# A fused convolution block on eight cores: earlier loads and statistics of the next images, small products on ScalarE

### Which function is being tuned?

```python
def _gn(v, G=32, eps=1e-5):
    g = v.reshape(B_, G, C_ // G, H_, W_)
    m = jnp.mean(g, axis=(2, 3, 4), keepdims=True)
    s = jnp.var(g, axis=(2, 3, 4), keepdims=True)
    return ((g - m) / jnp.sqrt(s + eps)).reshape(v.shape)

# x is (32, 64, 112, 112)
# layer 0: 3x3 convolution with the signs of the weights, times alpha
x = x + _L0_conv_ref(_gn(x), L0_conv_weight, L0_conv_alpha)
# layer 1: 1x1 w_in -> 8x8 patches: rfft2 * fft_filt, irfft2 -> depthwise 3x3 w_dw
#          -> gelu(first half of channels) * second half -> 1x1 w_out
x = x + _L1_conv_ref(_gn(x), w_in, w_dw, fft_filt, w_out)
```

### What does the change do?

- Three strips of the second image are loaded ahead of the first fold, as before; each further load now goes out ahead of a fold and not behind it, so the loads run one or two places earlier.
- 5 strips of the second image (3 before) have their statistics taken ahead of the first convolution; the last two follow convolutions 0 and 1. The group sums of that norm come after convolution 3 (before: 4).
- The statistics of the third image: strips 0 to 5 are taken behind convolutions 4, 5, 7, 8, 9 and 10, strip 6 in the fill; before, 0 to 3 behind convolutions 7 to 10, and 4 to 6 in one piece at the end of the fill.
- The constants `mult` and `smul` are made ahead of the first convolution (before: behind the fifth).
- The product of the mean with the signs and the shift (minus mean times scale) move from VectorE to ScalarE.
- The convolutions of the fourth image run in steps 12 to 18 (before 11 to 17), with step 11 left without one; the fourth image's statistics are taken one strip to a step.

```diff
-    CONV_FROM, CONV_STEPS = 4, 2 * STRIPS
-    NORM_FROM = CONV_FROM - 2
+    CONV_STEPS = [*range(4, 4 + STRIPS), *range(5 + STRIPS, 5 + 2 * STRIPS)]
+    NORM_STEPS = [step - 2 for step in CONV_STEPS]
-    FIRST_X1 = 3
-    GROUPX1_AFTER = STRIPS - FIRST_X1
-    GROUPX_STEP = 2
-    GROUP1_STEP = 4
+    FIRST_X1 = 5
+    GROUPX1_AFTER = STRIPS - FIRST_X1 + 1
+    X1_AHEAD = 3
+    X2_AFTER = {4: (0,), 5: (1,), 7: (2,), 8: (3,), 9: (4,), 10: (5,)}
+    GROUPX_STEPS = {NORM_STEPS[0]: 2, NORM_STEPS[STRIPS]: 3}
+    GROUP1_STEPS = {FILL_STEP + 3: 1, CONV_STEPS[STRIPS - 1] + 1: 2, CONV_STEPS[-1] + 1: 3}
     LOAD3_FROM = 2
-    STATS3 = {LOAD3_FROM + 1 + s: (s,) for s in range(STRIPS - 2)} | {LOAD3_FROM + STRIPS - 1: (STRIPS - 2, STRIPS - 1)}
+    STATS3 = {LOAD3_FROM + 1 + s: s for s in range(STRIPS)}
...
@@ SyncE
-            for s in range(FIRST_X1):
+            for s in range(X1_AHEAD):
                 load_x(1, s)
             fold_first()
-            ahead = [(1, s) for s in range(FIRST_X1, STRIPS)] + [(2, s) for s in range(STRIPS)]
+            ahead = [(1, s) for s in range(X1_AHEAD, STRIPS)] + [(2, s) for s in range(STRIPS)]
+            load_x(*ahead.pop(0))
             for at in range(FIRST, 2 * STRIPS):
+                load_x(*ahead.pop(0)) if ahead else None
                 fold(at)
-                if at - FIRST < len(ahead):
-                    load_x(*ahead[at - FIRST])
...
@@ ScalarE
+            def signs(n, layer):
+                own, ready, done = ((mvx, dve_aggx, act_signx), (mv1, dve_agg1, act_sign1))[layer]
+                act.wait_ge(ready, n + 1)
+                nc.scalar.activation(own[n][:, 2:6], c_signs[:], ACT.Copy, scale=own[n][:, 0:1]).then_inc(done, 1)
+
+            def shift(n, layer):
+                sums, rstd, nb, ready, done = ((groupx, rstdx, nbx, pool_rstdx, act_shiftx), (group1, rstd1, nb1, pool_rstd1, act_shift1))[layer]
+                act.wait_ge(ready, n + 1)
+                nc.scalar.activation(nb[n][:], sums[n][:, 5:6], ACT.Copy, scale=rstd[n][:]).then_inc(done, 1)
+                act.wait_ge(done, n + 1)
...
@@ VectorE, head
+            weights()
             for j in range(FIRST_X1):
                 stats_x(1, j)
             for j in range(STRIPS):
...
                 if j == GROUPX1_AFTER:
                     groups_x(1)
-                    shift_x(1)
-                    weights()
+                for k in X2_AFTER.get(j, ()):
+                    stats_x(2, k)
             channels_1(0)
             groups_1(0)
-            convolved(STRIPS, EARLY_BANKS[0])
-            shift_1(0)
-            stats_1(STRIPS)
-            stats_x(2, 0)
-            for j in range(1, EARLY):
+            for j in range(EARLY):
                 convolved(STRIPS + j, EARLY_BANKS[j])
                 if j + 1 < EARLY:
                     stats_1(STRIPS + j)
-                stats_x(2, j)
+                for k in X2_AFTER.get(STRIPS + j, ()):
+                    stats_x(2, k)
...
@@ VectorE, fill
                     if fill:
                         stats_1(STRIPS + FILL[0])
+                        stats_x(2, STRIPS - 1)
...
-                    if fill:
-                        for k in range(EARLY, STRIPS):
-                            stats_x(2, k)
```

More of the change, by code:

```diff
@@ L101, in shape_constants @@
     group = np.kron(np.full((BANDS, BANDS), 0.5), np.kron(np.eye(C // 2), np.full((2, 2), 0.5)))
-    signs = np.array([[(-1) ** band, (-1) ** c, (-1) ** (band + c)] for band in range(BANDS) for c in range(C)])
+    signs = np.array([[(-1) ** band, (-1) ** c, (-1) ** (band + c), -1] for band in range(BANDS) for c in range(C)])
     return {"forward": np.concatenate([basis, basis]), "pick": pick, "group": group, "signs": signs, "identity": np.concatenate([np.eye(C)] * BANDS),
@@ L186, in build @@
         c_group = sb("c_group", [128, 128])
-        c_signs = sb("c_signs", [128, 3])
+        c_signs = sb("c_signs", [128, 4])
         c_id = sb("c_id", [128, C])
@@ L223, in build @@
         bnx = sb("bnx", [128, 2 * STRIPS, 6])
-        norms = [[sb(f"norm{layer}_{n}", [128, 14]) for n in range(IMAGES)] for layer in range(2)]
+        norms = [[sb(f"norm{layer}_{n}", [128, 16]) for n in range(IMAGES)] for layer in range(2)]
         (mvx, groupx, varx, vex, rstdx, nbx), (mv1, group1, var1, ve1, rstd1, nb1) = (
-            [[norm[:, a:b] for norm in own] for a, b in ((0, 5), (5, 10), (10, 11), (11, 12), (12, 13), (13, 14))] for own in norms)
+            [[norm[:, a:b] for norm in own] for a, b in ((0, 6), (6, 12), (12, 13), (13, 14), (14, 15), (15, 16))] for own in norms)
         m_half = sb("m_half", [128, 1])
@@ L248, in build @@
         Y_LAST = {(0, 0): 2, (0, 1): 0, (1, 0): 1, (1, 1): 3, (2, 0): 2, (2, 1): 0}
-        Z_HEAD = PS[:, SLOT[3] + 1, 0:5]
-        Z_STEP = PS[:, SLOT[3], 506:511]
+        Z_HEAD = PS[:, SLOT[3] + 1, 0:6]
+        Z_STEP = PS[:, SLOT[3], 506:512]
         LAST = (IMAGES - 1, STRIPS - 1)
@@ L283, in build @@
         act_cross = sem("act_cross")
+        act_signx = sem("act_signx")
+        act_sign1 = sem("act_sign1")
+        act_shiftx = sem("act_shiftx")
+        act_shift1 = sem("act_shift1")
         dve_n32 = sem("dve_n32")
@@ L309, in build @@
         N_GROUPS = 4
-        N_GRP = 6
+        N_GRP = 5
         N_CONV = 2
@@ L394, in conv_at @@
         def conv_at(step):
-            return STRIPS + FILL[-1] + 1 + step - CONV_FROM if 0 <= step - CONV_FROM < CONV_STEPS else None
+            return 2 * STRIPS + CONV_STEPS.index(step) if step in CONV_STEPS else None
         def norm_at(step):
-            return STRIPS + FILL[-1] + 1 + step - NORM_FROM if 0 <= step - NORM_FROM < CONV_STEPS else None
+            return 2 * STRIPS + NORM_STEPS.index(step) if step in NORM_STEPS else None
         def crossed(b, third, half):
@@ L524, in image @@
                     step = n * STRIPS + t
[L525 to L528, removed]
+                    if step in GROUPX_STEPS:
+                        rstd_x(GROUPX_STEPS[step])
+                    if step in GROUP1_STEPS:
+                        rstd_1(GROUP1_STEPS[step])
                     low_nodes(b, s, 0)
@@ L549, in _ @@
         def _(act):
+            def signs(n, layer):
[7 more added lines that the diff above has]
+                act.wait_ge(done, n + 1)
             def strip32(at):
                 n, j = divmod(at, STRIPS)
-                if j == 0:
-                    act.wait_ge(dve_grpx, n * N_GRP + 6)
                 if at >= 2:
@@ L569, in normalise_patches @@
                 if s == 0:
-                    act.wait_ge(dve_grp1, n * N_GRP + 6)
+                    shift(n, 1)
                 if any_before:
@@ L659, in image @@
                         keep0(*up, 1)
+                    if step in GROUPX_STEPS:
+                        shift(GROUPX_STEPS[step], 0)
                     if norm_at(step) is not None:
@@ L676, in image @@
                         keep1(*up, 2)
-                    for at in range(4, NV):
-                        high_nodes(b, s, at)
+                    high_nodes(b, s, 4)
+                    high_nodes(b, s, 5)
+                    if step + 1 in GROUPX_STEPS:
+                        signs(GROUPX_STEPS[step + 1], 0)
+                    if step + 1 in GROUP1_STEPS:
+                        signs(GROUP1_STEPS[step + 1], 1)
+                    high_nodes(b, s, 6)
                     if front:
@@ L687, in _ @@
             nc.scalar.activation(warm[:], m_half[:], ACT.Gelu)
-            act.wait_ge(dve_grpx, N_GRP)
+            act.wait_ge(dma_groups, 16 * N_GROUPS)
+            signs(0, 0)
+            shift(0, 0)
             for at in range(FIRST):
                 strip16(at)
-            for at in range(FIRST, STRIPS + EARLY):
+            for at in range(FIRST, STRIPS):
                 strip32(at)
                 strip16(at)
+            signs(1, 0)
+            shift(1, 0)
+            for at in range(STRIPS, STRIPS + EARLY):
+                strip32(at)
+                strip16(at)
+            signs(0, 1)
             normalise_patches(0, 0, False)
@@ L724, in channels_x @@
                 dve.wait_ge(dve_bnx, n * 2 * STRIPS + 2 * STRIPS)
-                if n == 0:
-                    dve.wait_ge(dma_groups, 16 * N_GROUPS)
                 nc.vector.bn_aggr(mvx[n][:, 0:2], bnx[:].rearrange("p a b -> p (a b)")).then_inc(dve_aggx, 1)
-                dve.wait_ge(dve_aggx, 2 * n + 1)
-                nc.vector.tensor_scalar(mvx[n][:, 2:5], c_signs[:], mvx[n][:, 0:1], None, ALU.mult).then_inc(dve_aggx, 1)
             def spread(got, var, ve, sums, count, n):
@@ L744, in groups_x @@
                 spread(groupx[n], varx[n], vex[n], Z_STEP if n >= 2 else Z_HEAD, dve_grpx, n)
[L746 to L750, removed]
             def first32(j):
-                dve.wait_ge(dve_grpx, N_GRP)
+                dve.wait_ge(act_shiftx, 1)
```

(32 more changed lines are left out.)

### What did one profiled run look like?

One profiled execution on the slowest core, in us unless ns is written; L12 is line 12 of the kernel. 1 busy time (PEld: TensorE's weight loads), 2 busy tenths in 40 slices (PEclk: granted clock), 3 DMA queues, 4 the chain that ended last, 5 costly groups with the idle time before them and its releaser, 6 DMA issues. The chain is left out here.

```text
span 687.7 us, 26638 instructions; the slowest of 8 cores (681.8 to 687.7 us)
## 1 busy us (share of the span) xinstructions
PE 612.0 (89%) x11810; PEld 364.3 (53%) x11810; DVE 591.3 (86%) x803; ACT 415.3 (60%) x588; POOL 467.7 (68%) x241
## 2 busy tenths in 40 slices
PE   0296997998999998998999999998999989999995
PEld 0163654555656554555555655554566645666652
DVE  3585678899999989889988898788999988999996
ACT  0604423775767665664766756555777756777763
POOL 0414225797787777675877877576788877888884
PEclk9998899999999999999999999999999999999999
DMA  8875650221222201110111011000000000000001
GB/s 228 219 191 121 141 120 1 54 74 48 75 57 84 82 30 30 60 53 29 30 57 57 29 54 32 33 25 2 30 30 30 30 29 33 26 30 30 30 30 60
DMA packets 18154, 41.26 MB, mean 60 GB/s; under 512 B 3734, under 2 KB 10872, under 8 KB 18040
## 3 DMA queue, kind: packets, MB, share of 16 engines
q1 hardware_dynamic: 18040, 39.56, 20.8%
HBM read 13.63 MB, written 12.85 MB: 38 GB/s over the span
## 5 line engine op out<-in xcount | busy, mean ns | idle before, releaser
L518 POOL TENSOR_TENSOR v_lo<-v,v_hi 128x1024 f16<-128x1024 f32 x196 | 414.6, 2141 | 132.7 <-ACT v_hi L602 132.7
L602 ACT ACTIVATE v_hi<-v 128x1024 f16<-128x1024 f32 x196 | 202.4, 1053 | 73.5 <-PE PS L1096 42.2
L822 DVE TENSOR_TENSOR v<-PS,smul 128x1024 f32<-128x1024 f32 x196 | 233.1, 1216 | 6.1 <-PE PS L1079 4.0
L1079 PE MATMUL PS<-hf,c_nodes 64*64 64x512 f32 (+1 forms) x1792 | 200.5, 556 | 13.0 <-DVE X L786 4.9
L1032 PE MATMUL PS<-S,csign 128*64 128x448 f16 (+1 forms) x1092 | 106.8, 354 | 18.7 <-DMA S<-v_lo 18.1
L1096 PEld LDWEIGHTS PS<-c_ext,v_hi 64*128 64x128 f16 x3360 | 102.7, 94 | 33.5 <-issue 18.5
L812 DVE TENSOR_TENSOR hf<-PS,mult 128x1024 f32<-128x1024 f32 (+1 forms) x112 | 118.1, 1079 | 0.1
L1096 PE MATMUL PS<-c_ext,v_hi 64*128 64x60 f16 (+2 forms) x3360 | 110.3, 185 | 6.3 <-POOL v_lo L518 2.3
L1065 PE MATMUL PS<-win_sb,xf 64*128 64x256 f32 x784 | 106.4, 396 | 9.5 <-DVE v L822 9.2
L1096 PE MATMUL PS<-c_ext,v_lo 64*128 64x60 f16 (+2 forms) x3360 | 109.7, 185 | 0.0
L1079 PEld LDWEIGHTS PS<-hf,c_nodes 64*64 64x64 f32 x1792 | 56.0, 133 | 100.5 <-issue 30.8
(11 more groups left out here) (54 smaller groups left out, 423.1 us busy)
## 6 DMA issues: line engine op xcount, KB each, us to landing
X<-in_x SPq DMA_DIRECT2D x22, 448.0 KB, 5.2
out_x<-X SPq DMA_DIRECT2D x19, 448.0 KB, 2.5
S<-halves SPq DMA_DIRECT2D x56, 114.0 KB, 2.3
S<-v_hi SPq DMA_DIRECT2D x24, 114.0 KB, 4.3
S<-v_lo SPq DMA_DIRECT2D x24, 114.0 KB, 4.3
X<-in_x SPq DMA_DIRECT2D x3, 896.0 KB, 9.7
out_x<-X SPq DMA_DIRECT2D x4, 504.0 KB, 2.9
out_x<-X SPq DMA_DIRECT2D x5, 392.0 KB, 2.4
```

The source lines that it names most:

```text
L518: nc.gpsimd.tensor_tensor(v_of(v_lo, at), v32_of(b, s, at), v_of(v_hi, at), ALU.subtract).then_inc(pool_vlo, 1)
L602: nc.scalar.activation(v_of(v_hi, at), v32_of(b, s, at), ACT.Copy).then_inc(act_vhi, 1)
L822: nc.vector.tensor_tensor(v32[:, v_buf(b, s, at)], PS[:, bank:bank + 2, :].rearrange("p i (k c) -> p i k c", c=C2), smul[:].unsqueeze(1).u ...
L1079: last = nc.tensor.matmul(PS[img * 64:(img + 1) * 64, bank + patch, col:col + (k1 - k0) * C2], c_nodes[own, which * 64:(which + 1) * 64], ...
```

### What were the times without the change?

| | |
|---|---|
| time, median of 3 | 688.65 us (688.44 to 766.5) |
| the profiled execution, its own time | 689.53 us |
| its span on the slowest core (all: 681.8 to 687.7) | 687.7 us |
| TensorE matmul busy | 612.0 us, 89% |
| VectorE busy | 591.3 us, 86% |
| GpSimd busy | 467.7 us, 68% |
| ScalarE busy | 415.3 us, 60% |
| mean DMA rate over the span | 60 GB/s |
| 55 to 70 us: TensorE, VectorE busy | 8.54, 6.91 of 15 us |
| 160 to 260 us: TensorE, VectorE busy | 94.78, 93.19 of 100 us |

### What did the forecast say?

The prediction took a chain of waits in the head to set the pace, with no engine full. Its sum was 688.65 - 4.1 - 2.2 = 682.4 us, taken as 682.5, with a range of 678.5 to 687.5 us.

### What happened to the run time?

New time over old: 0.9837, so faster.

The changed kernel took 677.1 us (median of 4 runs, 676.63 to 679.15), the kernel before 688.88 us. The ratio is 0.9837, with a 95% interval of 0.9811 to 0.9863: 11.2 us less (9.4 to 13.0), where 6.3 us less were forecast. Now and then a run is disturbed and takes longer, whatever the kernel (one of four of the kernel before at 766.5 us, one of ten with a spare product from PSUM at 713 us, two of four with the convolution steps put back at 691 us), and such runs are left out of every ratio here.

A forecast was written before the change was run, and what follows sets the result against it.

The forecast's parts named there:

- the small products that move to ScalarE: In each norm: some tenths of a microsecond, counted as nothing because no total of work on TensorE changes.
- First term: In the head: group sums behind convolution 3, not 4, bring the second image's shift and eighth convolution forward by 4.1 us.
- if the DMA keeps up: In the head: the condition on which the folds and the eighth convolution move forward by the full 4.1 us.
- counter-argument: Head: two 448 KB loads ahead of the third strip's fold; 4.1 us lost, some 4 added, about 691 us; no own chance.
- Second term: End of the fill: 3.25 us of the third image's statistics shrink to a third, the others fill VectorE's idle time; 2.2 us.
- The fourth image's convolutions, one step later: In the steps: shifting these convolutions by a step was counted as nothing, with no total of work on TensorE changed.

### Why was the prediction wrong?

The forecast was 682.5 us, 678.5 to 687.5; measured were 677.1 us. It had the direction, but about half the size, and the time lies under its range.

**The main cause, which it counted as nothing.** It said of the small products that move to ScalarE that they are "some tenths of a microsecond for each norm" and change no total of work on TensorE. That step failed. With the sign products (the mean times the signs) and the shifts alone moved to ScalarE the old kernel fell from 688.99 to 682.2 us, 6.3 us less by the ratio (5.2 to 7.2), more than half of the 11.2 us of the whole change. In the kernel before, two of the sign products, of 3 columns, took 1.90 us each on VectorE (at 313.93 and 471.83 us), because GpSimd was in the middle of a subtraction of two SBUF tensors that takes 2.1 us; TensorE then waited 1.63 us for the wide product behind, and behind the first of them its granted clock went to 0.51 of full speed for 3.4 us. On ScalarE the same product takes 0.28 us in the steps, the clock stays full, and each of the two steps takes 22.28 us where they took 25.88 and 25.81. That it is GpSimd that holds such a product was tried with 15 spare ones in the changed kernel: with their source in SBUF 13 of them took 1.51 to 1.91 us and the kernel 711.0 us, with their source in PSUM all took 0.22 us and the kernel 686.2 us. The number was in the trace of before, as two rows of 1.90 us beside rows of 0.23 us of the same operation: "some tenths" is the length of the usual member of the group, not of these two. And a work total on TensorE that stays the same says nothing of its waits and its clock.

The Trainium skill states the mechanism: in "SBUF — State Buffer", section "Who interferes with whom", VectorE and GpSimd share one pair of ports as an exclusive lock, which a `tensor_scalar` from SBUF to SBUF can need in its two-port mode and an instruction with two SBUF inputs needs for its second input, and whoever comes second is fully blocked. The times agree with it: 1.90 us for four columns from SBUF beside a running subtraction, 0.22 us from PSUM; that the ports are the reason, no run here shows by itself. The times of the shift agree too, which had two SBUF inputs and took 1.12 to 1.91 us in four of its five uses in the steps, and 0.15 to 0.16 us in the head.

**First term, 4.1 us from the head: mis-sized.** The forecast moved the group sums of the second image's norm one convolution ahead and let its shift and the eighth convolution follow by the same 4.1 us. The eighth convolution, which opens the second image, started 1.8 us earlier (66.56 against 68.34 us; 1.3 us on the average of the cores). The first of ScalarE's pixel copies, one for each strip of layer 1, came at 75.4 and not 77.2 us on the average, again 1.8 us. The chain was the right one, but the condition "if the DMA keeps up" did not hold. The forecast's own counter-argument came true by half: two 448 KB loads now stand ahead of the third strip's fold, convolutions 1 to 3 waited for DMA (1.44, 0.54 and 0.38 us), and convolution 3 was added at 49.09 instead of 46.85 us. Between 20 and 50 us the median time from issue to landing of the folds of 114 KB was 6.2 and 6.6 us (high and low half), against 4.1 and 3.9 us before. That the loads do this was read from the traces and not tried by itself; the early statistics of the second image came with them in every run.

**Second term, 2.2 us from the third image's statistics, which stood in one piece of 3.25 us ahead of a product that TensorE waits for: too small.** With that part alone in the old kernel the time was 685.19 us, 3.4 us less by the ratio (2.3 to 4.5). The wait was priced rightly. What followed it was not: behind the 2.92 us wait, the granted clock of the kernel before averaged 0.57 from 121 to 125 us, and 16 matmuls took 3.61 us that take 1.95 us without it. A wait of TensorE was priced by its length alone.

**The fourth image's convolutions, one step later and counted as nothing: right.** With them put back in the changed kernel the stretch between the first and the last pixel copy took 553.35 us against 553.12.

Between the first and last pixel copy the parts nearly add up: 7.3 us for the small products and shifts, 3.6 us for the statistics, together 10.9 of 11.35 us. On the slowest core of the profiled executions the first copy came 2.1 us earlier, and 0.9 us were given back in the tail: 11.35 + 2.1 - 0.9 is the 12.6 us by which its span fell.

### What carries over to other kernels?

Read the slowest member of a group of small instructions and not its usual one, and put it beside GpSimd's timeline: if it ends when a GpSimd instruction ends, it was probably held; here a move to ScalarE freed it, and a source in PSUM did so for a spare copy. Price a wait of TensorE with what its clock does afterwards; here a held product of 1.35 to 1.9 us cost 1.2 to 2.0 us alone and 3.3 to 3.6 us where half clock followed. A spare copy of the suspected instruction, in two forms that differ in one operand, settles such a question in two runs.

### What did the runs show of the hardware that was not expected?

- 128x3 and 128x4 products on VectorE took up to 1.90 us beside a GpSimd subtraction of two SBUF tensors, 0.23 us beside none, and 0.22 us beside one with the source in PSUM. An aggregation of 84 columns and the wide PSUM product kept their 0.52 and 1.16 to 1.21 us beside it.
- Waits of 1.63 and 0.43 us close together were followed by half clock, but not always. In the kernel before one core of the eight kept full clock in both intervals with held products, which took 24.26 us there and 25.8 to 25.9 us on most others; with the small products back on VectorE in the changed kernel one product of 1.90 us had no half clock behind it on the slowest core and one of 1.57 us had.
- Whether half clock follows is not fixed by the kernel. With the third image's statistics moved alone, the slowest core had it in the same two steps as in the kernel before, but three of the eight cores took 24.26 or 24.27 us in the first of these steps and six 24.25 or 24.26 us in the second, which is the time without it.
- The changed kernel still has small instructions that are probably held. The three of 128x1 on VectorE that follow the third image's group sums took 2.05 us at 116.21 us, beside subtractions of GpSimd from 111.40 to 117.73 us, and take 0.73 us in the head. What moving them would bring was not tried.
